# Edge products of a ViT tower as high and low parts, with the grey image made half an image earlier

## Chip, cores and metric

The kernel runs on one NeuronCore of one Trainium2 chip. The metric is the device time of one launch, in microseconds (us). Engines are named as in the profile: PE is TensorE (PEld its weight loads), DVE VectorE, ACT ScalarE, POOL GpSimd, SP SyncE, which here only issues DMAs (its rows are marked SPq).

## The reference

Sixteen images of 3 x 256 x 256 become token rows by an edge filter; one attention with 16 heads and a window of 128, one causal attention with 16 query and 4 key heads, and a mixture of 8 experts with 2 chosen per token follow. What matters here is the first step:

```python
gray = jnp.einsum('bchw,c->bhw', x, w)[:, None]
edges = jax.lax.conv_general_dilated(gray, scharr, window_strides=(1, 1), padding='SAME', ...)
edge = jnp.sqrt(jnp.square(edges)).sum(axis=1) / 2      # two filters, 3 x 3 each
h = jnp.concatenate([broadcast(cls_tok), edge], axis=1)
h = h + attention1(layernorm(h), W_qkv, W_out)
h = h + block2(layernorm(h), ...)                       # second attention and the experts
```

## The kernel before

**Images and turns.** Images are handled in pairs, slot s = 0 and 1. A turn is one pass of `run(...)` over one attention of one image: 8 head pairs p, each with scores s_p (rows of keys, for the maxima), transposed scores st_p (for the exponentials), and every second pair a product pv with the values and a turning mt_n of the row maxima. One image takes two turns. `BODY` holds four turns (two images) and is repeated `TURNS` = 6 times; `FIRST` (three turns and a start) comes before it, `LAST` after it, and then comes a phase in which the experts are computed tile by tile.

**Order.** Every engine walks the same list (`go_through`) and executes those stages that it has a share in. The list is written by hand: `run` puts the attention's own stages in order, and at "asides" 0 to 15 (two per head pair) it inserts stages of other images from small tables. In this text an odd turn is one that runs the first attention to its end (the 1st and 3rd of `BODY`, with tables `BACK` and `FRONT`), an even turn is the 2nd or 4th (tables `MIDDLE` and `EDGES`). In the first half of a turn (p = 0 to 3) the scores s4 to s7 of the turn's own attention are made, in the second half s0 to s3 of the next one. So a turn's `qst` and `kst` (turned queries and keys) have to be there in the middle of the turn before.

**The edge filter.** `gray` (DVE, 3 instructions) makes the grey image of one slot in an f32 tile of 128 rows x 2 x 258. The filter's vertical taps are banded matrices, the horizontal ones are shifts of the moving operand: for each of two filters f, `conv` does 3 matmuls 128x128 by 128x512 in f32 (`band`), and one with 6 rows of contraction (`edgew`, `halo`) for the rows that cross from one half of the image to the other. `halo` (SP) copies those rows with six DMAs of 1 KB each. ACT takes the absolute value, DVE sums (`sum1`). In an even turn the table `EDGES` has gray at aside 3, conv0 at 8, conv1 at 12, sum1 at 14.

**SP's list.** SP issues DMAs strictly in the list's order, and a wait for data holds all that stand behind it. Around the border from an odd to an even turn it has: the row maxima mt0 (L521, `qst<-mT`), the queries for the next first attention (`queries`, aside 15; L506 and four L509, after the odd turn's st7), the row maxima mt1 of the turn that has just begun (L521), its keys for the next first attention (`keys`, aside 0; four L515), in some turns the load of an image (L462), the halo (L489, L490), the row maxima mt2. st2 waits for the rows of mt1, st4 for those of mt2; s0 of the next attention waits for its queries and keys.

The tile types matter: `F32R` tiles (`qst`, `kst`, and the experts' `w13h`, `w13l`, `xT`) are multiplied in one pass each, f32 tiles give two MATMUL records per product.

## Time and profile before

| | |
|---|---|
| median of 3 runs | 1702.34 us (1700.65 to 1703.93) |
| the profiled execution's own time | 1701.2 us |
| its span, first to last instruction | 1699.6 us |
| mean granted clock of TensorE | 0.939 of full |
| PE busy | 1401.3 us (82%) |
| DVE busy | 881.2 us (52%) |
| ACT busy | 543.0 us (32%) |

The span has three parts: a start with the class token and the first turns (to about 210 us), the body of turns (to about 1120 us, some 66.8 us per image), the end of the attention (to about 1237 us) and the experts (from about 1278 us). A busy share is a mean over all of them; what a microsecond on one engine is worth is read from the chain of waits in the part where it stands.

### The profile page before, as it was taken

The page shows a single profiled execution, that of the slowest core. Times are in us where ns is not written, and L with a number is a line of the kernel's source. Part 1 is how long each engine was busy: PE and PEld are TensorE (multiplying, and loading weights), DVE is VectorE, ACT ScalarE, POOL GpSimd, SP SyncE. Part 2 cuts the span into 40 slices and gives each one's busy share as a digit, 9 for nine tenths or more (in the row PEclk, how much of TensorE's full clock was granted, in tenths as well). Part 3 has the DMA queues.
Part 4 walks back from the last instruction along what each step waited for, and adds up shares of the span by engine and source line. Part 5 has one row for each costly group of instructions (what it writes and reads, how often), then busy time and mean ns, then how long its engine had stood idle before and what let it go on. Part 6 is the DMA issues. An engine that isn't in the chain of part 4 may idle for free.

```text
span 1699.6 us, 28730 instructions
## 1 busy us (share of the span) xinstructions
PE 1401.3 (82%) x9447; PEld 1056.1 (62%) x9448; DVE 881.2 (52%) x3126; ACT 543.0 (32%) x981; POOL 399.4 (23%) x552
## 2 busy tenths in 40 slices
PE   2576688898898988989988989885607999999994
PEld 0354466667567666666676676664406888888883
DVE  3333366667566666666675666663472333333331
ACT  0121233433334334334343343432242222222221
POOL 6000112121221121221212211211151333333332
PEclk9687899999999999999999999997658999999997
DMA  3222324225234333433342342321344223323224
GB/s 112 75 70 52 98 68 140 80 81 152 69 90 135 95 96 99 125 103 99 100 128 74 109 118 75 97 69 48 121 166 135 47 50 50 50 50 50 50 50 118
DMA packets 74721, 152.65 MB, mean 90 GB/s; under 512 B 14953, under 2 KB 53498, under 8 KB 70202
## 3 DMA queue, kind: packets, MB, share of 16 engines
q1 hardware_dynamic: 60314, 130.76, 26.7%
q0 software_dynamic: 14304, 20.53, 6.5%
q8 instruction: 63, 1.03, 0.3%
q14 instruction: 40, 0.33, 0.1%
HBM read 96.99 MB, written 56.27 MB: 90 GB/s over the span
## 4 chain that ended last, share of the span: by engine, by line
PE 57%; DVE 15%; DMA 10%; issue 5%; ACT 5%; SPq 4%; POOL 3%; POOLq 0%; DVEq 0%; ACTq 0%
PE bank L1114 6%; PE unit L1114 5%; PE bank L929 5%; PE bank L897 5%; DMA qst<-mT 4%; PE bank L979 4%; PE bank L919 3%; PE unit L1003 3%; PE unit L1129 3%; PE bank L1129 3%; PE bank L1016 3%; ACT prob L756 3%; SPq L509 3%; DVE mx L1320 3%; DMA qd<-qhl 2%
## 5 line engine op out<-in xcount | busy, mean ns | idle before, releaser
L756 ACT ACTIVATE prob<-unit 128x768 f32<-128x768 f32 x256 | 207.2, 809 | 170.8 <-PE unit L1006 163.4
L1004 PE MATMUL unit<-qst,kst 128*128 128x256 f32 x512 | 199.5, 419 | 0.0
L1003 PE MATMUL unit<-mask_t,identb 128*128 128x384 bf16 x512 | 172.6, 337 | 11.6 <-DMA qst<-mT 9.5
L1320 DVE TENSOR_REDUCE mx<-unit 128x2 f32<-128x512 f32 (+1 forms) x256 | 174.9, 683 | 4.3 <-PE unit L952 4.3
L941 PE MATMUL bank<-mask_s,identb 128*128 128x260 bf16 x256 | 73.4, 287 | 108.3 <-DVE mx L1316 68.5
L952 PE MATMUL unit<-kst,qst 128*128 128x256 f32 (+1 forms) x512 | 161.9, 375 | 0.0
L951 PE MATMUL unit<-mask_s,identb 128*128 128x256 bf16 (+1 forms) x512 | 140.3, 292 | 17.0 <-DVE mx L1320 10.4
L411 POOL TENSOR_TENSOR idle<-small 128x1 f32<-128x1 f32 x159 | 29.9, 188 | 430.4 <-DVE pos L1508 174.2
L979 PE MATMUL bank<-prob,v 128*17 128x256 f32 (+1 forms) x2048 | 111.3, 336 | 9.9 <-ACT prob L756 8.3
L897 PE MATMUL bank<-gray,band 128*128 128x512 f32 x192 | 91.3, 612 | 32.6 <-DVE gray L1285 32.6
L687 POOL DMA_INDIRECT acc<-yo,orow x72 | 112.6, 1564 | 11.8 <-issue 2.5
L1006 PE MATMUL unit<-qst,kst 128*128 128x128 f32 x512 | 114.5, 224 | 0.0
L945 PE MATMUL bank<-kst,qst 128*128 128x130 f32 x512 | 111.5, 301 | 0.0
L952 PEld LDWEIGHTS unit<-kst,qst 128*128 128x128 f32 x512 | 107.2, 209 | 0.0
L1316 DVE TENSOR_REDUCE mx<-bank 128x2 f32<-128x260 f32 x256 | 107.0, 418 | 0.0
L1004 PEld LDWEIGHTS unit<-qst,kst 128*128 128x128 f32 x512 | 102.6, 200 | 6.5 <-issue 3.9
L738 ACT ACTIVATE mT<-bank 8x256 f32<-8x256 f32 x128 | 46.8, 365 | 181.4 <-PE bank L962 181.3
L941 PEld LDWEIGHTS bank<-mask_s,identb 128*128 128x128 bf16 x256 | 25.4, 99 | 124.5 <-issue 59.9
L1114 PE MATMUL unit<-w13h,xT 128*128 x288 | 100.5, 410 | 1.1 <-DVE xT L1566 1.1
L1114 PE MATMUL bank<-w13h,xT 128*128 x288 | 100.6, 410 | 0.2
L1006 PEld LDWEIGHTS unit<-qst,kst 128*128 128x128 f32 x512 | 98.3, 192 | 0.0
L1315 DVE COPY scls<-bank 128x2 f32<-128x2 f32 x256 | 39.2, 153 | 101.7 <-PE bank L945 99.9
(257 smaller groups left out, 2881.3 us busy)
## 6 DMA issues: line engine op xcount, KB each, us to landing
qst<-qd SPq DMA_DIRECT2D x128, 256.0 KB
kst<-kd SPq DMA_DIRECT2D x64, 258.0 KB, 5.9
qd<-qhl SPq DMA_DIRECT2D x32, 512.0 KB, 2.8
xin<-in_x SPq DMA_DIRECT2D x32, 384.0 KB, 5.2
xt<-hs SPq DMA_DIRECT2D x72, 132.0 KB, 2.1
kd<-khl SPq DMA_DIRECT2D x16, 516.0 KB, 2.9
w13l<-in_w SPq DMA_DIRECT2D x4, 2048.0 KB, 14.1
kst<-kd SPq DMA_DIRECT2D x64, 64.5 KB, 3.1
```

Of the source, the lines that this page charges most:

```text
L687: pool.indirect_dma_start(out=acc, in_=yo[n][:], in_offset=None, compute_op=ALU.add, out_offset=bass.IndirectOffsetOnAxis(ap=orow[n][:, 0: ...
L756: act.activation(prob[p % 4][:], unit[1][:, :, 0:TC], ACT.Exp).then_inc(sem("exp"), 1)
L897: pe.matmul(gbank(i, s, f"conv{f}")[:], band[:, f, dx], z.gray[:, :, dx:dx + HW], start=(dx == 0), stop=False)
L945: ins = pe.matmul(near[:, u * QC:(u + 1) * QC], qst[a][:, n, 0:P], kst[a][:, key_place(n, a), 0:QC], start=False, stop=(u == 1))
L951: pe.matmul(bank[u][:, skip:KC], identb[:], mask_s[:, a, QC + skip:SC], start=True, stop=False)
L952: ins = pe.matmul(bank[u][:, skip:KC], qst[a][:, n, P:2 * P], kst[a][:, key_place(n, a), skip:KC], start=False, stop=True)
L979: ins = pe.matmul(bank[5][32 * j:32 * j + HD + 1, c + t * P:c + 2 * P], z.v[a][:, t, h // rep], w[:, t * 2 * P:2 * P + t * P], start=(t == ...
L1003: pe.matmul(o[:, 0:TC], identb[:], mask_t[:, a], start=True, stop=False)
L1004: pe.matmul(o[:, 0:2 * P], kst[a][:, key_place(n, a), 2:P + 2], qst[a][:, n], start=False, stop=False)
L1006: ins = pe.matmul(o[:, 2 * P:TC], kst[a][:, key_place(n, a), P + 2:KC], qst[a][:, n, P:2 * P], start=False, stop=True)
L1114: ins = pe.matmul(bank[2 + 2 * n + half][:], xT[n][:, part, k * P:(k + 1) * P], w[:, k, bass.ds(e, 1), half * FFN:(half + 1) * FFN], start ...
L1320: dve.tensor_reduce(z.mx[:, 1, heads], far[:, :, skip:KC], AX.X, ALU.max).then_inc(sem("max"), 1)
```

## The change

The grey image and the filter matrices are each split in a high part (rounded to `F32R`) and a low part (the difference, rounded). Each f32 product becomes three F32R products: high by high, low matrix by high image, high matrix by low image. The halo product becomes one F32R product over 70 rows: rows 0 to 5, 32 to 37 and 64 to 69 hold the three combinations. The grey image `gray_raw`, its parts `gray_h`, `gray_l` and `halo_rows` are now one tile for both slots. ACT makes `gray_h` (one copy), DVE `gray_l` (one subtraction). In the body the grey image moves from aside 3 of the even turn to aside 12 of the odd turn ahead of it, its parts to 14 and 15, with the halo's DMAs at `gray_l`. One image load moves from the 1st to the 4th turn of `BODY`. Several stage names are split (qk1 in q1, lq1, k1, lk1 and so on), with the same order on each engine.

```diff
-        EDGES = {3: ["gray"], 8: ["conv0"], 12: ["conv1"], 14: ["sum1"]}
+        EDGES = {8: ["conv0"], 12: ["conv1"], 14: ["sum1"]}
+        IMAGE = {12: ["gray"], 14: ["gray_h"], 15: ["gray_l"]}
+        LATE_IMAGE = {13: ["gray"], 14: ["gray_h"], 15: ["gray_l"]}
...
-                 + run(None, (1, 1, 0), None, [(1, 0, MIDDLE), (2, 0, THIRD_FRONT), (1, 0, FETCH[1]), (2, 0, QUERIES[0])])
+                 + run(None, (1, 1, 0), None, [(1, 0, MIDDLE), (2, 0, THIRD_FRONT), (2, 1, LATE_IMAGE), (1, 0, FETCH[1]),
+                                               (2, 0, QUERIES[0])])
...
         BODY = (run((0, 0, 1), (1, 0, 0), (0, 1, 1),
-                    [(0, 1, KEYS[1]), (2, 0, LOAD), (0, 0, BACK), (1, 1, FRONT), (1, 1, QUERIES[0])])
+                    [(0, 1, KEYS[1]), (0, 0, BACK), (1, 1, FRONT), (2, 0, IMAGE), (1, 1, QUERIES[0])])
...
                 + run((0, 1, 1), (1, 1, 0), (1, 0, 1),
-                      [(1, 0, KEYS[1]), (0, 1, BACK), (2, 0, FRONT), (2, 0, QUERIES[0])])
+                      [(1, 0, KEYS[1]), (0, 1, BACK), (2, 0, FRONT), (2, 1, IMAGE), (2, 0, QUERIES[0])])
                 + run((1, 1, 0), (1, 0, 1), (2, 0, 0),
-                      [(2, 0, KEYS[0]), (1, 1, MIDDLE), (2, 1, EDGES), (1, 1, QUERIES[1])]))
+                      [(2, 0, KEYS[0]), (3, 0, LOAD), (1, 1, MIDDLE), (2, 1, EDGES), (1, 1, QUERIES[1])]))
...
             def halo(i, s):
                 sp.wait_ge(sem("gray"), i * 2 + s + 1)
-                for dx in range(3):
-                    sp.dma_start(z.halo[dx:dx + 1, 1], z.gray[P - 1:P, 0, dx:dx + HW]).then_inc(sem(f"halo{s}"), 16)
-                    sp.dma_start(z.halo[3 + dx:4 + dx, 0], z.gray[0:1, 1, dx:dx + HW]).then_inc(sem(f"halo{s}"), 16)
+                for row, part in ((0, gray_h), (32, gray_h), (64, gray_l)):
+                    sp.dma_start(halo_rows[row:row + 3, 1].bitcast(F32), three(part[P - 1:P, 0, :].bitcast(F32)))\
+                        .then_inc(sem(f"halo{s}"), 16)
+                    sp.dma_start(halo_rows[row + 3:row + 6, 0].bitcast(F32), three(part[0:1, 1, :].bitcast(F32)))\
+                        .then_inc(sem(f"halo{s}"), 16)
...
+            def gray_high(i, s):
+                act.wait_ge(sem("gray_raw"), i * 2 + s + 1)
+                act.activation(gray_h[:], gray_raw[:], ACT.Copy).then_inc(sem("gray_high"), 1)
...
                 for dx in range(3):
-                    pe.matmul(gbank(i, s, f"conv{f}")[:], band[:, f, dx], z.gray[:, :, dx:dx + HW],
-                              start=(dx == 0), stop=False)
+                    for m, (w, part) in enumerate(((band_h, gray_h), (band_l, gray_h), (band_h, gray_l))):
+                        pe.matmul(gbank(i, s, f"conv{f}")[:], w[:, f, dx], part[:, :, dx:dx + HW],
+                                  start=(dx == 0 and m == 0), stop=False)
...
-                pe.matmul(gbank(i, s, f"conv{f}")[:], edgew[:, f], z.halo[:], start=False, stop=True)\
+                pe.matmul(gbank(i, s, f"conv{f}")[:], edgew[:, f], halo_rows[:], start=False, stop=True)\
...
+            def gray_low(i, s):
+                dve.wait_ge(sem("gray_high"), i * 2 + s + 1)
+                dve.tensor_tensor(gray_l[:], gray_raw[:], gray_h[:].bitcast(F32), ALU.subtract).then_inc(sem("gray"), 1)
```

How the change moves instructions shows best at three places. The first is SP at the border from an odd to an even turn of the body. Before, from the queries on (`qst<-qd` are the queries, `qst<-mT` the row maxima mt1 and `kst<-kd` the keys; `xin` is the image load):

```order
L506 DMA qst<-qst 2x4096 [waits st]
L509 DMA qst<-qd 16x4096 [waits qd01]
L509 DMA qst<-qd 16x4096 x3
L521 DMA qst<-mT 1x4x256 [waits bank6_read]
L521 DMA qst<-mT 1x4x256
L515 DMA kst<-kd 16x4128 [waits kd01]
L515 DMA kst<-kd 16x4128 x3
L462 DMA xin<-in_x 128x3x256 [waits gray]
L462 DMA xin<-in_x 128x3x256
L489 DMA halo<-gray 1x16x16 [waits gray]
```

SP at the same place after the change:

```order
L501 DMA halo<-gray_h 3x1x256 [waits gray]
L503 DMA halo<-gray_h 3x1x256
L501 DMA halo<-gray_h 3x1x256
L503 DMA halo<-gray_h 3x1x256
L501 DMA halo<-gray_l 3x1x256
L503 DMA halo<-gray_l 3x1x256
L520 DMA qst<-qst 2x4096 [waits st]
L523 DMA qst<-qd 16x4096 [waits qd01]
L523 DMA qst<-qd 16x4096 x3
L535 DMA qst<-mT 1x4x256 [waits bank6_read]
L535 DMA qst<-mT 1x4x256
L529 DMA kst<-kd 16x4128 [waits kd01]
```

The six halo DMAs, with their wait for the finished grey parts, stood behind the queries, the row maxima and the keys; they now stand ahead of all three.

The second place is DVE in the last two head pairs of the odd turn. Before, the maxima of s2 (`mx<-unit`) are followed at once by the ranks of the router (`ew` to `pos`) and the maxima of s3:

```order
L1319 COPY scls<-unit 128x2 [waits s]
L1320 TENSOR_REDUCE mx<-unit 128x2
L1482 TENSOR_SCALAR ew<-ew 128x2 [waits etop]
L1484 RECIPROCAL row<-ew 128x2 [waits vector_own]
...
L1508 CAST pos<-posf 128x4 [waits vector_own]
L1315 COPY scls<-bank 128x2 [waits s]
```

DVE at the same place after the change, to the first maxima of the even turn:

```order
L1351 TENSOR_REDUCE mx<-unit 128x2
L1307 TENSOR_SCALAR gray_raw<-xin 128x2x256 [waits xin0]
L1309 SCALAR_TENSOR_TENSOR gray_raw<-xin,gray_raw 128x2x256 [waits vector_own]
L1312 SCALAR_TENSOR_TENSOR gray_raw<-xin,gray_raw 128x2x256 [waits vector_own]
L1516 TENSOR_SCALAR ew<-ew 128x2 [waits etop]
...
L1542 CAST pos<-posf 128x4 [waits vector_own]
L1346 COPY scls<-bank 128x2 [waits s]
...
L1361 SCALAR_TENSOR_TENSOR nm<-mx,nm 128x2x4 [waits vector_own]
L1317 TENSOR_TENSOR gray_l<-gray_raw,gray_h 128x516 [waits gray_high]
```

The three instructions of the grey image come between the maxima of s2 and the ranks, and the low part comes after the maxima of s3 and their negation (`nm`).

The third place is PE at conv0 of an even turn. Before, `x3` are the three f32 products (two records each in the trace):

```order
L962 MATMUL bank<-ident,nm 8x128 x2
L897 MATMUL bank<-gray,band 128x512 x3
L901 MATMUL bank<-halo,edgew 128x512
L1003 MATMUL unit<-mask_t,identb 128x384
L1004 MATMUL unit<-qst,kst 128x256
```

PE at the same place after the change (the left-out rows repeat the three products for the other two shifts):

```order
L983 MATMUL bank<-ident,nm 8x128 x2
L918 MATMUL bank<-gray_h,band_h 128x512
L918 MATMUL bank<-gray_h,band_l 128x512
L918 MATMUL bank<-gray_l,band_h 128x512
...
L922 MATMUL bank<-halo,edgew 128x512
L1024 MATMUL unit<-mask_t,identb 128x384
```

Nothing else moves on PE there: st4 stands behind conv0 as before.

## Rows read from the trace of the kernel before

**Rows 1.** The page: busy time of the engines, share of the span, instructions
```profile
PE 1401.3 (82%) x9447; PEld 1056.1 (62%) x9448; DVE 881.2 (52%) x3126; ACT 543.0 (32%) x981; POOL 399.4 (23%) x552
```

**Rows 2.** PE in order of time at conv0 (start, us, idle before)
```profile
561.61 2.74 PE L897 MATMUL bank<-gray,band 128*128 128x512 f32 x6
564.28 1.12 PE L901 MATMUL bank<-halo,edgew 6*128 6x512 f32 x2
565.33 0.34 PE L1003 MATMUL unit<-mask_t,identb 128*128 128x384 bf16 x1
```

**Rows 3.** PE and its weight loads in order of time, experts' F32R products
```profile
1400.35 0.49 PE L1114 MATMUL bank<-w13h,xT 128*128 x1
1400.67 0.39 PE L1114 MATMUL bank<-w13l,xT 128*128 x1
...
1402.98 0.40 PE L1114 MATMUL bank<-w13h,xT 128*128 x1
...
1400.68 0.42 PEld L1114 LDWEIGHTS bank<-w13h,xT 128*128 128x128 f32 x2
```

**Rows 4.** The chain of waits in order of time, an odd turn's end
```profile
411.70 0.54 SPq L506
...
415.02 0.65 SPq L521
...
418.22 7.87 DMA kst<-kd
```

**Rows 5.** PE in order of time behind that chain
```profile
420.57 0.34 PE L1003 MATMUL unit<-mask_t,identb 128*128 128x384 bf16 x1
...
426.18 0.27 PE L941 MATMUL bank<-mask_s,identb 128*128 128x260 bf16 x1 [1.32 <-DMA kst<-kd]
```

**Rows 6.** SP's DMA issues in order of time, same place, later image
```profile
612.18 0.54 SPq L506 DMA_DIRECT2D qst<-qst  x1
...
616.36 1.32 SPq L521 DMA_DIRECT2D qst<-mT  x2
...
621.18 0.54 SPq L489 DMA_DIRECT2D halo<-gray  x1
...
624.92 1.28 SPq L521 DMA_DIRECT2D qst<-mT  x2
```

**Rows 7.** PE in order of time, st2 of that turn
```profile
621.42 0.34 PE L1003 MATMUL unit<-mask_t,identb 128*128 128x384 bf16 x1 [0.25 <-DMA qst<-mT]
```

**Rows 8.** DVE in order of time, around the same border
```profile
609.30 0.16 DVE L1482 TENSOR_SCALAR ew<-ew 128x2 f32<-128x2 f32 x1
...
610.53 0.17 DVE L1490 TENSOR_TENSOR rk<-bank,counts 128x16 f32<-128x16 f32 x1 [0.60 <-PE bank L1070]
...
613.20 0.17 DVE L1330 SCALAR_TENSOR_TENSOR nm<-mx,nm 128x8 fp32r<-128x8 f32 x1
...
619.27 0.43 DVE L1280 TENSOR_SCALAR gray<-xin 128x512 f32<-128x512 f32 x1
...
621.07 0.15 DVE L1315 COPY scls<-bank 128x2 f32<-128x2 f32 x1
```

**Rows 9.** Groups by line and shape: nearest to the new split (mean ns)
```profile
L1362 DVE TENSOR_TENSOR hf<-hf,tmpf 128x512 f32<-128x512 f32 x16 | 11.3, 705 | 16.0 <-ACT tmpf L733 16.0
```

**Rows 10.** PE in order of time, first instruction after an idle stretch
```profile
1124.02 0.31 PE L941 MATMUL bank<-mask_s,identb 128*128 128x260 bf16 x1 [1.87 <-DVE mx L1316]
...
1290.15 1.12 PE L1122 MATMUL bank<-ident,sg 128*128 128x128 f32 x4 [4.68 <-DMA w2s<-in_w]
```

**Rows 11.** Stretches of 2 us behind them (PEclk third from the end)
```profile
1124.00:1126.00 2.00, 1.98 (x15) 1.36 (x19) 1.97 (x10) 0.00 (x0) 0.04 (x1) 0.53 0.38 131
...
1292.00:1294.00 2.00, 2.00 (x6) 1.59 (x5) 0.00 (x0) 0.00 (x0) 0.00 (x0) 0.50 0.00 0
```

**Rows 12.** SP and PE in order of time, last fetch before the body
```profile
196.09 0.55 SPq L506 DMA_DIRECT2D qst<-qst  x1
...
205.73 0.38 PE L941 MATMUL bank<-mask_s,identb 128*128 128x260 bf16 x1 [8.85 <-issue]
```

More of the change, by code:

```diff
@@ L38 @@
 MT += MT % 2
-GAP = 640
+GAP = 1472
 EPAIRS = (MT - 4) // 2
@@ L208, in vit_tower @@
         kst.append(sb(A, "kst1", [P, NKV, KC], F32R))
+        gray_raw = sb(A, "gray_raw", [P, NT, HW + 2])
+        gray_h = sb(A, "gray_h", [P, NT, HW + 2], F32R)
+        gray_l = sb(A, "gray_l", [P, NT, HW + 2], F32R)
+        halo_rows = sb(A, "halo", [70, NT, HW], F32R)
         yf = sb(A, "yf", [P, NT, D])
@@ L305, in run @@
             return mixed
-        FIRST = ([(1, 0, x) for x in ("gray", "cls_norm", "conv0", "cls_turn", "conv1", "cls_qkv", "sum1", "norm1",
-                                      "cls_keys", "tr_y1", "qk1", "queries0", "keys0", "v1", "cls_rest")]
+        FIRST = ([(1, 0, x) for x in ("gray", "gray_h", "gray_l", "cls_norm", "conv0", "cls_turn", "conv1", "cls_qkv", "sum1", "norm1",
+                                      "cls_keys", "tr_y1", "q1", "lq1", "k1", "lk1", "queries0", "keys0", "v1", "cls_rest")]
                  + lead((1, 0, 0))
@@ L326, in vit_tower @@
         TURNS = ITERS - 2
-        USES = {"conv0": ["conv0"], "conv1": ["conv1"], "tr_y1": ["tr_y1"], "qk1": ["q1", "k1"], "v1": ["v1"],
+        USES = {"conv0": ["conv0"], "conv1": ["conv1"], "tr_y1": ["tr_y1"], "q1": ["q1"], "k1": ["k1"], "v1": ["v1"],
                 "tr_o1": ["tr_o1"], "out1": ["out1"], "tr_y2": ["tr_y2"],
@@ L363, in steps @@
                 for ahead, s, stage in part.order:
-                    if stage in stages:
+                    if stage in stages and (i + ahead) * 2 + s < B:
                         stages[stage](i + ahead if ahead else i, s)
@@ L479, in _, with three @@
                 for side in range(2):
-                    dst = edgew[3 * side:3 * side + 3, f, (P - 1) * side:(P - 1) * side + 1]
-                    sp.dma_start(dst, scharr[f, 0, 2 * side, :].unsqueeze(1)).then_inc(sem("edgew"), 16)
+                    for row in range(3 * side, 70, 32):
+                        dst = edgew_raw[row:row + 3, f, (P - 1) * side:(P - 1) * side + 1]
+                        sp.dma_start(dst, scharr[f, 0, 2 * side, :].unsqueeze(1)).then_inc(sem("edgew"), 16)
             load(0, 1)
             sp.wait_ge(sem("cleared"), CLEARED_FRONT)
+            def three(row):
+                return bass.AP(row.tensor, row.offset, [list(row.ap[0]), [1, 3], [1, HW]])
             def halo(i, s):
-                z = slots[s]
                 sp.wait_ge(sem("gray"), i * 2 + s + 1)
-                for dx in range(3):
-                    sp.dma_start(z.halo[dx:dx + 1, 1], z.gray[P - 1:P, 0, dx:dx + HW]).then_inc(sem(f"halo{s}"), 16)
-                    sp.dma_start(z.halo[3 + dx:4 + dx, 0], z.gray[0:1, 1, dx:dx + HW]).then_inc(sem(f"halo{s}"), 16)
+                for row, part in ((0, gray_h), (32, gray_h), (64, gray_l)):
[3 more added lines that the diff above has]
+                        .then_inc(sem(f"halo{s}"), 16)
             def store(i, s, a):
@@ L541, in _ @@
                              for a in range(2) for n in range(QUADS)}
[L542 to L543 removed]
+            go_through(sp, {"scatter": gate_up_weights, "load": load, "gray_l": halo, "xn": residual,
+                            "lk1": lambda i, s: store(i, s, 0), "low2": lambda i, s: store(i, s, 1),
                             "queries0": lambda i, s: queries(i, s, 0), "queries1": lambda i, s: queries(i, s, 1),
@@ L792, in _ @@
             share = {"cls_turn": lambda i, s: class_turned(), "cls_rest": lambda i, s: class_rest(),
-                     "conv0": lambda i, s: edges(i, s, 0), "conv1": lambda i, s: edges(i, s, 1), "qk1": high1, "v1": values1, "qkv2": rows2, "qk2": high2, "lgt": second_share}
+                     "gray_h": gray_high,
+                     "conv0": lambda i, s: edges(i, s, 0), "conv1": lambda i, s: edges(i, s, 1), "q1": high_q1, "k1": high_k1, "v1": values1, "qkv2": rows2, "qk2": high2, "choose": second_share}
             for g in ("tr_y1", "tr_o1", "tr_y2", "tr_o2", "tr_x"):
```

82 lines of the change are left out of this document (44 added, 38 removed).

## The prediction, made before the changed kernel was run

> **What bounds the kernel now.** I read the page first, for the engines' shares [rows 1]: PE is busy for 82% of the span, DVE for 52%. That makes PE the first suspect, but its share is a mean over a body of turns and a phase of experts, so the second view was the chain of waits in one border from an odd to an even turn, and the third the order of time of each engine there. In the chain the reader is to see that SP's list stands on it: from the queries' first DMA at 411.70 through the row maxima at 415.02 to the keys, whose last DMA is issued at 418.22 and lands 7.87 us later [rows 4]. PE then waits 1.32 us for it, at 426.18 [rows 5]. At the same border of a later image the row maxima go out at 616.36, only when the queries' DMAs are through, and st2 waits 0.25 us for them [rows 6, 7]. So in the first half of an even turn PE and SP are level: whatever makes either later makes the turn later. Around conv0 it is PE itself: product follows product without an idle stretch, and the first instruction of st4 starts when the halo product is issued [rows 2].
>
> **What the products give back.** Before, one filter takes from 561.61 to the start of st4 at 565.33, which is 3.72 us [rows 2]. After, it is ten F32R products of 512 columns. The experts do exactly such products, from 1400.67 to 1402.98 ten steps, which is 0.231 us each, with the first step 0.32 [rows 3]: 0.32 + 9 x 0.231 = 2.40 us. One filter gets 1.32 us shorter, an image 2.64. Bounds: 2.2 (every step at 0.26) to 2.9 (no longer first step). In an even turn both filters lie on the path, conv0 ahead of st4 and its exponential, conv1 ahead of the turned queries that go out by SP; DVE, POOL and ACT have done what stands behind a filter before it ends, so I count the 2.64 whole.
>
> A rule speaks against this term. In this row the weight load of 0.42 us for two products begins at 1400.68, inside the product that runs from 1400.67, so loads lie under products [rows 3]. The Trainium skill (TensorE: Matmul & The Clock Gate, Part 3: Packing small matmuls) says that a weight load overlaps a running matmul only when the two use different row groups; here all use all 128 rows. By that rule the ten loads would add to the filter and the term would change its sign; the result is the last rival below.
>
> **What SP's new order costs.** The body has 12 such borders (6 passes of two images). Before, the queries go out at 612.18, as soon as st7 is done. After, the six halo DMAs stand ahead, and they wait for `gray_l`. When is that made? DVE now makes the grey image after the maxima of s2, at 609.30; that takes from 619.27 to 621.07, 1.80 us [rows 8]. The ranks, the maxima of s3 and their negation, which end at 613.37 before, move by that, less the 0.60 us for which DVE waits for the router's product before [rows 8]: to about 614.5. The parts cost 0.70 us each at most, as the sum of two tiles of 512 columns does [rows 9]; `gray_h` on ACT lies under the ranks, `gray_l` on DVE comes behind them. So `gray_l` is ready near 615.1, 2.9 us after the queries went out before. DVE's own lateness there (1.2 us for s3, hence s4) reaches PE but stays ahead of st2, where SP's is larger. Then the six DMAs: 621.18 to 624.92 before, 3.74 us [rows 6]. The new ones move three rows each with one issue; between 2.5 us (0.41 each, as fast as the shorter issues of this list) and 4.0. I take 3.74, since the same queue issued the same count. Queries, row maxima and keys all go out 2.9 + 3.74 = 6.6 us later.
>
> Who waits for them: st2 for the row maxima of mt1, behind it the output product, the sum, and s0 of the next attention for the keys. The slack before is 0 to 0.8 us (0.25 of waiting in one turn, none in the other; there the keys were waited for). The even turn is therefore 6.1 to 6.6 us late at s0, 6.4 taken. What is taken away at aside 3 (grey image and halo in the even turn) gives nothing: DVE was in time there, and the row maxima mt2 behind the halo, at 624.92, are needed only after conv0 [rows 6].
>
> PE stands still for about 5 us then: it would come to st2 1.2 us later than before, the rows come 6.1 to 6.4 later. What that does to its clock is seen at two places. After an idle stretch of 1.87 us the granted clock is 0.53 in the next 2 us; after one of 4.68 us it is still 0.50 in the stretch that begins 2 us after the restart [rows 10, 11], that is 1.2 GHz instead of 2.4. If the body's PE work goes at half speed for some 4 us, 2 us are lost, part of it under waits for DVE. Bounds 0 and 2.2; I take 1.1.
>
> **The sum.** An even turn: + 6.4 + 1.1 - 2.64 = + 4.9 us. Twelve of them: + 58. Outside the body: image 0 waits for the split of the matrices and of the grey image (about 2.3 us of DVE copies, estimated from 0.70 per 512 columns [rows 9] for two times 768, and 0.7 + 0.7 for the image) and gains less in its two filters, + 2.7; image 1 is held by its halo as before, 0; images 2 and 3 give 2.64 each, - 5.3; and in the last turn before the body the halo of image 3 stands ahead of the queries that go out at 196.09 and for which PE idles until 205.73 [rows 12]: + 4.1 (0.3 for `gray_l`, 3.74 for the DMAs). Together + 1.5, between - 3 and + 6. The experts' phase is not touched. The profiled execution took 1701.2 us, within 0.1% of the median of 1702.34: + 60 gives 1761, or 1762 against the median.
>
> **The rivals.** *SP's lateness is absorbed, and the kernel is faster.* If the rows and keys had slack that the trace does not show, or the halo's DMAs cost next to nothing, only the products count: 12 x 2.64 + 5.3 - 2.7 = 34 us, 1668. It decides at a lateness of 2.6 us per border. Against it: the row maxima were already late by 0.25 us and the keys by 1.32 [rows 5, 7], and `gray_l` alone is 2.9 us behind. Chance 0.06.
>
> *Gain and stall balance.* Cheap halo issues (2.5), `gray_l` earlier (2.3, ranks pushed less), 0.8 of slack, and a clock that stays: 4.0 - 2.64 = 1.4 per border, + 17: 1705 to 1722. Chance 0.14; a quarter of it within 0.2%.
>
> *The lateness as forecast, with or without the clock's share.* 1722 to 1785, chance 0.70; most likely 1762.
>
> *More goes wrong at the same place.* The row maxima mt2 now stand behind keys and an image load in every even turn; if st4 waits for them 1 us, or the clock stays down through conv0, a border costs 7 us: 12 x 7 + 1.5 = 86, 1788. Chance 0.07.
>
> *Weight loads stand in the open.* A filter is then 10 x (0.231 + 0.19) = 4.2 us, 0.5 longer than before, an image 1.0 longer: 12 x (7.5 + 1.0) + 8 = 110, 1811. (0.19 is one load of the row's pair beyond its overlap.) Against it stands the row of the experts. By the skill's rule above this is what would come; the trace disagrees with it. Chance 0.03.
>
> **How the numbers follow.** 0.2% (3.4 us) is about what a measurement of this kernel can tell from no change. Faster holds the first rival and a little of the second: 0.07. Same: 0.05. Slower: 0.88. The range leaves out 0.1 on each side: at the low end the absorbed case and the cheaper half of the balanced one, at the high end what lies beyond 1788. 1716 to 1788.
>
> **What would show it.** In the changed kernel's trace: ten products per filter, about 0.23 us apart; at each even turn's start six halo issues ahead of the queries, starting some 3 us after st7 ends; an idle stretch of PE of 4 to 5.5 us ahead of the first `mask_t` product of st2, put down to the DMA of `qst<-mT`, in 12 turns; behind it a granted clock below 1; in the chain SP's lines of halo, queries and rows in every even turn. The steps fall if the PE waits for `qst<-mT` stay below 2 us each (SP's lateness hidden), if the products are more than 0.26 us apart (the gain), or if the clock stays at 1.00 behind the stall (the clock's share). The number is wrong above all if `gray_l` or the new halo DMAs take another time than the old rows say, since every microsecond there counts twelve times.

## The result, and the profile after

The changed kernel takes 1763.24 us (median of 4, 1761.16 to 1766.88), the kernel before 1701.49 us beside it (median of 4, 1697.52 to 1703.93): a ratio of 1.0367, 95% interval 1.0341 to 1.0394. It is 62 us slower; forecast were 60. The profiled execution took 1761.16 us, its span is 1759.3 us and the mean granted clock 0.927 (before 0.939).

The page of the changed kernel, busy times as in [rows 1]:

```profile
PE 1375.1 (78%) x9511; PEld 1086.5 (62%) x9512; DVE 890.8 (51%) x3146; ACT 553.2 (31%) x997; POOL 402.0 (23%) x550
```

PE has 26.2 us less work and yet takes longer: its share fell from 82 to 78%. The waits of PE in the body (from 200 to 1150 us of the span; us in total, times, longest) say where the time is. First the kernel before, then the changed one:

```profile
PE unit L1003 <- DMA qst<-mT: 9.5, 15, 1.0
...
PE unit L1024 <- DMA qst<-mT: 72.6, 25, 5.9
```

This is the wait of `st` for the row maxima: 72.6 us in 25 waits, the longest 5.9, where it was 9.5 us in 15. Twelve of the 25, ahead of st2 at the twelve borders, hold 63.9 us. PE's waits for DVE's maxima (`mx`) grew much less, from 65.0 to 72.2 us. Where the rows' lateness comes from is seen on SP, whose issues at one border from an odd to an even turn are these (compare [rows 6]):

```profile
642.98 0.71 SPq L501 DMA_DIRECT2D halo<-gray_h  x1
...
646.47 0.63 SPq L503 DMA_DIRECT2D halo<-gray_l  x1
647.14 0.54 SPq L520 DMA_DIRECT2D qst<-qst  x1
647.72 2.42 SPq L523 DMA_DIRECT2D qst<-qd  x4
650.19 1.32 SPq L535 DMA_DIRECT2D qst<-mT  x2
651.55 2.42 SPq L529 DMA_DIRECT2D kst<-kd  x4
```

The six halo issues start at 642.98 and the queries go out behind them at 647.14. What held the first of them is on DVE (compare [rows 8]):

```profile
637.19 0.42 DVE L1307 TENSOR_SCALAR gray_raw<-xin 128x512 f32<-128x512 f32 x1
...
639.52 0.17 DVE L1524 TENSOR_TENSOR rk<-bank,counts 128x16 f32<-128x16 f32 x1
...
642.26 0.69 DVE L1317 TENSOR_TENSOR gray_l<-gray_raw,gray_h 128x516 fp32r<-128x516 f32 x1
```

`gray_l` ends at 642.95, 0.03 us ahead of the first issue. PE at the same border (compare [rows 2, 5, 7]); the first line is the last product of st7 in the kernel before, the second the same product after:

```profile
611.93 0.22 PE L1006 MATMUL unit<-qst,kst 128*128 128x128 f32 x1
...
639.82 0.22 PE L1027 MATMUL unit<-qst,kst 128*128 128x128 f32 x1
641.13 0.28 PE L962 MATMUL bank<-mask_s,identb 128*128 128x260 bf16 x1 [1.09 <-DVE mx L1347]
...
655.47 0.50 PE L1024 MATMUL unit<-mask_t,identb 128*128 128x384 bf16 x1 [5.30 <-DMA qst<-mT]
...
656.75 3.42 PE L950 MATMUL bank<-w_out,yT 128*128 128x256 f32 x8
...
662.72 0.27 PE L962 MATMUL bank<-mask_s,identb 128*128 128x260 bf16 x1 [1.06 <-DVE mx L1347]
...
664.78 0.48 PE L918 MATMUL bank<-gray_h,band_h 128*128 128x512 f32 x1
665.10 0.39 PE L918 MATMUL bank<-gray_h,band_l 128*128 128x512 f32 x1
...
667.20 0.34 PE L1024 MATMUL unit<-mask_t,identb 128*128 128x384 bf16 x1
```

PE stands still for 5.30 us ahead of st2, as in all twelve borders (5.1 to 5.9 us), and the output product behind it takes 3.42 us where a later one in the same trace takes 1.94. The chain of waits ends on the same DMA (start, us):

```profile
650.89 4.53 DMA qst<-mT
```

At this border the chain names not SP's issues ahead of it but ACT's `yT`, which ends at 650.81. That releaser is inferred, and the times speak against it: the first of the two row issues began at 650.19, directly behind the queries', and the pair takes 1.32 us as in [rows 6]. Where no `yT` stands near, in the version "grey early" below, the chain does run through halo, queries and rows.

The granted clock there (stretches of 2 us; PEclk is the third figure from the end):

```profile
651.00:653.00 2.00, 0.00 (x0) 0.00 (x0) 0.00 (x0) 0.00 (x0) 0.00 (x0) 0.98 1.20 262
653.00:655.00 2.00, 0.00 (x0) 0.00 (x0) 0.00 (x0) 0.00 (x0) 0.00 (x0) 0.50 1.02 227
655.00:657.00 2.00, 1.53 (x7) 1.53 (x8) 0.00 (x0) 0.01 (x1) 0.00 (x0) 0.50 0.84 173
657.00:659.00 2.00, 2.00 (x6) 1.55 (x6) 0.00 (x0) 0.80 (x1) 0.00 (x0) 0.50 0.85 185
659.00:661.00 2.00, 2.00 (x13) 1.67 (x12) 0.75 (x2) 0.00 (x0) 0.00 (x0) 0.82 1.12 329
```

It falls to 0.50, that is 1.2 GHz, while PE stands still, and stays there until about 660, some 4.3 us into the work.

**A measure for the body.** The start of conv0 in the first and in the last even turn of the trace lie 12 borders apart. Before these are 228.07 and 1029.08, so one image takes (1029.08 - 228.07) / 12 = 66.75 us; after, 232.39 and 1095.48, so 71.92: + 5.17 per border, 62.1 in all. Up to the first conv0 it is 4.3 us more, from the last one to the end 6.7 us less (670.5 before, 663.8 after). All versions below are read with the same measure.

Each image's time can be cut in four by the start of instructions of PE. Means over the twelve borders, us:

| | before | changed | difference |
|---|---|---|---|
| conv0 to the last product of st7 (holds both filters) | 50.02 | 47.33 | - 2.69 |
| from there to st2 (holds the stall) | 9.28 | 15.67 | + 6.39 |
| st2 to s7, behind the output product | 2.59 | 4.14 | + 1.55 |
| s7 to the next conv0 | 4.86 | 4.79 | - 0.07 |

The third row is the same work on either side: its 1.55 us are what the half clock takes there.

### The profile page after: what moved, and what is told of

It is laid out like the page before. It is cut to its first block, busy times and chain, and to the rows that moved or that the text cites. A ratio compares the mean times of both kernels' runs of the same rounds, so it can differ in the third digit from the quotient of the medians.

```text
span 1759.3 us, 28886 instructions
## 1 busy us (share of the span) xinstructions
PE 1375.1 (78%) x9511; PEld 1086.5 (62%) x9512; DVE 890.8 (51%) x3146; ACT 553.2 (31%) x997; POOL 402.0 (23%) x550
## 4 chain that ended last, share of the span: by engine, by line
PE 52%; DVE 17%; DMA 12%; ACT 5%; issue 5%; SPq 4%; POOL 3%; POOLq 0%; DVEq 0%; ACTq 0%
DMA qst<-mT 6%; PE bank L950 6%; PE bank L1137 5%; PE unit L1137 5%; PE bank L1000 4%; PE bank L918 4%; PE bank L940 3%; DVE mx L1351 3%; PE unit L1152 3%; PE unit L1024 3%; PE bank L1152 3%; ACT prob L774 3%; PE bank L1037 3%; DMA qd<-qhl 2%; SPq L523 2%
## 5 line engine op out<-in xcount | busy, mean ns | idle before, releaser
L1024 PE MATMUL unit<-mask_t,identb 128*128 128x384 bf16 x512 | 176.2, 344 | 75.9 <-DMA qst<-mT 73.9
L1025 PE MATMUL unit<-qst,kst 128*128 128x256 f32 x512 | 205.1, 429 | 0.0
L1024 PEld LDWEIGHTS unit<-mask_t,identb 128*128 128x128 bf16 x512 | 51.5, 101 | 100.2 <-DMA qst<-mT 80.7
L1025 PEld LDWEIGHTS unit<-qst,kst 128*128 128x128 f32 x512 | 105.2, 205 | 6.2 <-issue 3.6
L1027 PEld LDWEIGHTS unit<-qst,kst 128*128 128x128 f32 x512 | 101.3, 198 | 0.0
L1605 DVE TENSOR_TENSOR sg<-sg,bank 128x512 f32<-128x512 f32 x36 | 24.7, 687 | 124.7 <-ACT sg L845 124.7
```

The costliest lines, as they stand in the source:

```text
L1024: pe.matmul(o[:, 0:TC], identb[:], mask_t[:, a], start=True, stop=False)
L1025: pe.matmul(o[:, 0:2 * P], kst[a][:, key_place(n, a), 2:P + 2], qst[a][:, n], start=False, stop=False)
L1027: ins = pe.matmul(o[:, 2 * P:TC], kst[a][:, key_place(n, a), P + 2:KC], qst[a][:, n, P:2 * P], start=False, stop=True)
```

## The experiments

Theory: the body loses because the halo's DMAs, and the low part that they wait for, stand in SP's list ahead of queries, row maxima and keys, and because PE's long stall costs its clock; the products alone gain 2.64 us per image. Main rivals: DVE's work on the grey image in the odd turn is the cause, or the split products bring nothing on the path. The ratios of the table are to the kernel before run beside each version (medians from 1699.12 to 1703.92 us); the last two columns are of one trace of each.

| version | us (median) | ratio to before, 95% interval | first and last conv0 | us per border |
|---|---|---|---|---|
| before | 1701.49 | 1 | 228.07, 1029.08 | 66.75 |
| changed | 1763.24 | 1.0367, 1.0341 to 1.0394 | 232.39, 1095.48 | 71.92 |
| halo late | 1675.67 | 0.9872, 0.9843 to 0.9901 | 231.53, 1009.58 | 64.84 |
| products only | 1683.48 | 0.9924, 0.9898 to 0.9950 | 229.49, 1013.71 | 65.35 |
| order only | 1738.87 | 1.0252, 1.0218 to 1.0286 | 231.74, 1067.61 | 69.66 |
| halo before keys | 1705.33 | 1.0036, 1.0017 to 1.0056 | 230.37, 1039.39 | 67.42 |
| grey early | 1724.21 | 1.0134, 1.0083 to 1.0184 | 233.83, 1054.80 | 68.41 |
| halo twice | 1836.51 | 1.0791, 1.0738 to 1.0845 | 253.40, 1168.71 | 76.28 |
| fill, all turns | 1762.42 | 1.0350, 1.0299 to 1.0400 | 240.46, 1082.55 | 70.17 |
| grey early, halo late | 1665.39 | 0.9775, 0.9726 to 0.9824 | 230.62, 997.23 | 63.88 |
| fill, body only | 1743.72 | 1.0232, 1.0207 to 1.0257 | 235.81, 1078.51 | 70.23 |
| that order, old products | 1699.37 | 0.9983, 0.9966 to 0.9999 | 225.56, 1028.06 | 66.88 |
| products only, low part early | 1666.69 | 0.9785, 0.9760 to 0.9810 | 226.13, 995.22 | 64.09 |

### Halo late

```diff
-        EDGES = {8: ["conv0"], 12: ["conv1"], 14: ["sum1"]}
+        EDGES = {3: ["halo"], 8: ["conv0"], 12: ["conv1"], 14: ["sum1"]}
...
-            go_through(sp, {"scatter": gate_up_weights, "load": load, "gray_l": halo, "xn": residual,
+            go_through(sp, {"scatter": gate_up_weights, "load": load, "halo": halo, "xn": residual,
```

> The changed kernel with one edit: the six halo DMAs are issued at aside 3 of the even turn, behind the queries, the row maxima mt1 and the keys, and ahead of the row maxima mt2, where the kernel before had its own. The grey image and its parts stay in the odd turn, the products stay split. Theory (the queries, row maxima and keys behind the halo in SP's list are what costs): the stall ahead of st2 goes, and what is left is the filters' 2.64 us per image: 12 x 2.64 + 5.3 - 2.7 = 34 us under the kernel before, about 1667 us, between 1655 and 1682. Rival 1 (DVE's work on the grey image in the odd turn is what makes the even turn late, the DMAs are hidden): stays above 1740. Rival 2 (the split products bring nothing on the path): about 1702.

1675.67 us. This edit takes 87.6 us off the changed kernel (1763.24 - 1675.67), and the rivals fall at once: with the grey image where it was and the same products, moving six DMA issues turns a kernel 3.7% slower into one 1.3% faster. A border takes 64.84 us, which is 1.91 less than before and not 2.64. Its PE rows show why:

```profile
603.38 0.28 PE L962 MATMUL bank<-mask_s,identb 128*128 128x260 bf16 x1 [1.09 <-DVE mx L1347]
```

This is s4, the first scores of the even turn, behind st7. It waits 1.09 us for the maxima of s3, which DVE makes behind the grey image and the ranks. The kernel before has no wait there. In the changed kernel it stands too (641.13, above), hidden behind SP's larger lateness.

### Products only

```diff
-        EDGES = {8: ["conv0"], 12: ["conv1"], 14: ["sum1"]}
+        EDGES = {3: ["gray"], 4: ["gray_h"], 5: ["gray_l"], 8: ["conv0"], 12: ["conv1"], 14: ["sum1"]}
```

Against the changed kernel this undoes the moved image, its halo and its loads.

> The split products alone, on the order of the kernel before: grey image, high part and low part are made at asides 3, 4 and 5 of the even turn, the halo DMAs go out behind them, and the image loads stand where they stood. Theory: nothing is ahead of the queries, rows and keys, so about 34 us under the kernel before, 1667 us, between 1655 and 1682, and level with the version whose halo DMAs alone are late, within 10 us. Rival 1 (the image work in the odd turn costs by itself): this one is faster than that version by over 1 us per border, 12 us or more. Rival 2 (the products bring nothing, or their weight loads stand in the open): 1702 to 1712.

1683.48 us, 1.5 over the upper end. The products gain on the path (the second rival falls), but a border is only 1.40 us shorter. PE waits 1.67 us for the maxima ahead of s0 of the next turn where it was 1.06, since `gray_l` on DVE now stands ahead of them, and up to 0.3 us for the halo. So both places for the low part, in the odd turn or at aside 5 of the even one, cost some of the gain.

### Order only

```diff
-        EDGES = {3: ["gray"], 8: ["conv0"], 12: ["conv1"], 14: ["sum1"]}
+        IMAGE = {12: ["gray"], 15: ["halo"]}
...
+        EDGES = {8: ["conv0"], 12: ["conv1"], 14: ["sum1"]}
```

Against the kernel before, with its loads moved as in the change.

> The new order alone, with the products of the kernel before: the grey image is made at aside 12 of the odd turn and the halo DMAs go out at its aside 15, ahead of the queries; there is no high and no low part; the image loads are moved as in the changed kernel. Theory: the changed kernel lost 61.7 us net; with the 2.64 us of the filters added back that is 7.7 us per border. Here the low part need not be waited for (0.7 to 1.4 us), so 6.3 to 7.0 us per border times 12, and about 4 outside the body: 80 to 88 us above the kernel before, 1781 to 1790; range 1770 to 1797. Rival (the split products cost, not the order): below 1740.

1738.87 us: slower as the theory has it, but by 2.91 us per border and not 6.3 to 7.0. Half of my expectation was wrong. SP and PE rows:

```profile
630.22 1.21 SPq L523 DMA_DIRECT2D qst<-mT  x2
631.47 0.55 SPq L491 DMA_DIRECT2D halo<-gray  x1
...
635.22 0.56 SPq L508 DMA_DIRECT2D qst<-qst  x1
```

```profile
644.18 0.34 PE L1005 MATMUL unit<-mask_t,identb 128*128 128x384 bf16 x1 [1.81 <-DMA qst<-mT]
```

```profile
644.10:646.10 2.00, 1.92 (x12) 1.79 (x13) 0.00 (x0) 0.81 (x1) 0.00 (x0) 1.00 0.77 194
```

Without a low part the halo goes out 0.04 us behind the row maxima ahead of it, while st7 is still being made. The stall is 1.8 us and the clock behind it stays at 1.00. I had taken 0.7 to 1.4 us for the low part's absence. It is 3.7 us (the first halo issue stands 0.56 us ahead of the last product of st7 here, 3.17 behind it in the changed kernel, both in the mean), and nearly all of the clock's share with it: st2 to s7 takes 2.69 us in the mean. At two of the twelve borders the clock fell all the same, behind stalls of 1.88 and 2.03 us:

```profile
365.07 0.34 PE L1005 MATMUL unit<-mask_t,identb 128*128 128x384 bf16 x1 [2.03 <-DMA qst<-mT]
...
367.00:369.00 2.00, 2.00 (x8) 1.46 (x6) 0.17 (x1) 0.00 (x0) 0.00 (x0) 0.50 0.84 167
```

### Halo before keys

```diff
+        EDGES0 = {0: ["halo"]}
...
-                      [(1, 1, KEYS[0]), (2, 1, LOAD), (1, 0, MIDDLE), (2, 0, EDGES), (1, 0, QUERIES[1])])
+                      [(2, 0, EDGES0), (1, 1, KEYS[0]), (2, 1, LOAD), (1, 0, MIDDLE), (2, 0, EDGES), (1, 0, QUERIES[1])])
```

> The changed kernel with the halo DMAs at aside 0 of the even turn: behind the queries and the row maxima mt1, ahead of the keys alone. Theory (every entry of SP's list behind the halo is late, and the keys have little slack): st2 waits for its row maxima as little as before, and the keys come 4.2 us late, of which 0 to 1 us is slack, with about 1 us for the clock: + 4.2 - 0.5 + 1 - 2.64 = + 2 us per border, 1726 us, range 1705 to 1745. Rival (only the row maxima matter, the keys have slack enough): as the version with the halo behind both, near 1667.

1705.33 us, at the low end. A border is 2.58 us longer than with the halo behind the keys (67.42 - 64.84), for 4.2 us of lateness. The wait is now ahead of s0 of the next attention, for the keys and no longer for the rows:

```profile
PE bank L963 <- DMA kst<-kd: 35.2, 13, 3.6
PE unit L1025 <- DMA qst<-mT: 8.9, 14, 1.1
```

PE's wait ahead of s0 is 2.3 to 3.6 us at the twelve borders, and the clock behind it falls to half here too, as at the border where it waited 2.42 us, at 631.92:

```profile
634.00:636.00 2.00, 2.00 (x10) 1.60 (x7) 0.93 (x2) 1.00 (x3) 0.77 (x2) 0.50 0.00 0
```

Of the 2.58 us, s0 comes 1.72 later in the mean (against s7), and the other 0.86 lie in the work behind it. The keys go out 4.1 us later, so they had some 2.4 us of slack, more than the 0 to 1 that I had given them; the rival that they have enough falls too.

### Grey early

```diff
-        IMAGE = {12: ["gray"], 14: ["gray_h"], 15: ["gray_l"]}
+        IMAGE = {4: ["gray"], 5: ["gray_h"], 6: ["gray_l"], 15: ["halo"]}
```

> The changed kernel with the grey image, its high and its low part at asides 4, 5 and 6 of the odd turn instead of 12, 14 and 15; the six halo DMAs stay at aside 15, ahead of the queries. The wait for the low part goes, the six issues stay. From the version that has the new order with the old products: it loses 2.8 us per border (69.6 against 66.8), its stall ahead of st2 is 1.5 to 1.8 us and the clock stays at 1.00. Theory (the low part's lateness makes the stall long, and the long stall costs the clock): + 2.8 + 0.4 (a halo block of 4.16 instead of 3.75) - 2.64 (filters) = + 0.6 us per border or less, with 2 to 6 outside the body: 1709 us, range 1690 to 1725. Rival (the six issues ahead of the queries cost by themselves, wherever the low part is): 1735 or more.

1724.21 us, just inside the range and far from the middle of it. A border takes 68.41 us: 3.51 less than in the changed kernel for the image work moved away, and 1.66 more than before. The stall ahead of st2:

```profile
636.67 0.50 PE L1024 MATMUL unit<-mask_t,identb 128*128 128x384 bf16 x1 [2.93 <-DMA qst<-mT]
```

```profile
636.60:638.60 2.00, 1.93 (x8) 1.85 (x9) 0.00 (x0) 0.41 (x1) 0.00 (x0) 0.51 1.02 223
```

It is 2.93 us, where I had put it from the 1.8 of the version above: this version doesn't wait 1.09 us for DVE at s4, so PE comes to st2 earlier and stands still longer, and its halo block is 0.4 us longer. And behind 2.93 us the clock is at half. So it is not the low part's lateness alone that costs the clock: the six issues are enough, at ten of the twelve borders. At the other two it stayed at full, behind stalls of 2.97 and 3.10 us:

```profile
774.80 0.34 PE L1024 MATMUL unit<-mask_t,identb 128*128 128x384 bf16 x1 [3.10 <-DMA qst<-mT]
...
774.80:776.80 2.00, 2.00 (x12) 1.87 (x13) 0.00 (x0) 0.81 (x1) 0.00 (x0) 1.00 0.96 206
```

The chain of waits at the border of 636.67 runs through SP's list:

```profile
627.40 0.63 SPq L503
...
628.07 0.54 SPq L520
...
631.12 0.66 SPq L535
...
631.83 4.79 DMA qst<-mT
```

### Halo twice

```diff
+                for row, part in ((0, gray_h), (32, gray_h), (64, gray_l)):
+                    sp.dma_start(halo_more[row:row + 3, 1].bitcast(F32), three(part[P - 1:P, 0, :].bitcast(F32)))\
+                        .then_inc(sem(f"halo{s}"), 16)
...
-                    pe.wait_ge(sem(f"halo{s}"), 16 * 6 * (i + 1))
+                    pe.wait_ge(sem(f"halo{s}"), 16 * 12 * (i + 1))
```

> The changed kernel with twelve halo DMAs instead of six, the second six from the same parts into a tile of their own that nothing reads, in the same place of SP's list. Theory (SP's lateness is paid in full): six more issues take 4.2 us in each of 12 borders and in the last turn before the body, 13 x 4.2 = 55 us over the changed kernel's 1763: 1818 us, range 1805 to 1835, with a stall of 9.5 us ahead of st2. Rival (the lateness is the low part's alone, and the DMAs lie beside other work): below 1790.

1836.51 us, 1.5 over the upper end, 73.3 over the changed kernel. A border grows by 4.36 us (76.28 - 71.92) for six more issues of 4.2 us in all, and the stall reads

```profile
624.96 0.50 PE L1030 MATMUL unit<-mask_t,identb 128*128 128x384 bf16 x1 [9.51 <-DMA qst<-mT]
```

as expected, 4.2 over 5.3. What I missed is before the body: the first conv0 comes 21.0 us later (253.40 against 232.39), not 4.2, since the images ahead of the body have their halo blocks there too.

### Fill, in all turns and in the body alone

```diff
+                if p == 2 and a == 1:
+                    wait_met(pe, sem("exp"), units + p)
+                    for n in range(30):
+                        pe.matmul(bank[2][:, 0:TC], identb[:], mask_t[:, a], start=True, stop=True)
```

> The changed kernel with 30 further bf16 products of 384 columns, identity by mask, into the bank that st2 is about to overwrite, ahead of PE's wait for the row maxima in every turn on the second attention pair, st2 alone. They fill some 4.8 of the 5.3 us in which PE stands still, and change no result. Theory (behind the stall the granted clock is 0.50 for about 5 us, and 2 us are lost by it on the path): the clock stays at 1.00 and the border is 2.0 us shorter, 12 x 2.0 = 24 us under the changed kernel: 1739 us, range 1733 to 1752. Rival 1 (the half clock lies under waits for DVE and costs nothing): 1763. Rival 2 (the products overshoot the wait): above 1763.

1762.42 us: no gain in the total, which speaks for the first rival. But a border is 1.75 us shorter (70.17 against 71.92), 21.0 in all. It was spent outside. The fill also stands in three turns that have no stall (in the trace at 228.34, at 1138.95 and at 1200.58), about 5 us each, and the stretch from the last fetch of queries to the end was longer by 5.7 us (1762.6 - 1239.30 against 1759.3 - 1241.73), in which the clock differs from version to version (see "Outside the body" below). So one more run, with the condition `and at[0] is body` added:

> The kernel with the 30 filling products, now only in the even turns of the body, where PE stands still; the three turns outside the body in which they cost 5 us each are without them. The interval from one conv0 to the next fell from 71.92 to 70.17 us with the fill, and the gain was spent outside the body. Theory (the half clock behind the stall costs 1.75 us per border): 12 x 1.75 = 21 us under the changed kernel's 1763, 1742 us, range 1736 to 1750, with 70.2 us from conv0 to conv0. Rival (the clock's loss returns elsewhere): 1757 or more.

1743.72 us, with 70.23 us per border; the rival falls. Rows at one border, and the clock at the next:

```profile
574.05 5.04 PE L1021 MATMUL unit<-mask_t,identb 128*128 128x384 bf16 x30
...
579.41 0.34 PE L1028 MATMUL unit<-mask_t,identb 128*128 128x384 bf16 x1 [0.32 <-DMA qst<-mT]
```

```profile
650.00:652.00 2.00, 2.00 (x13) 1.70 (x12) 0.00 (x0) 0.81 (x1) 0.00 (x0) 1.00 0.98 215
```

At the next border st2 starts at 649.47: PE works through the stall and beyond it at 1.00. The halo's DMAs are as in the changed kernel and so is the lateness of the rows: from the product ahead of the stall to st2 it takes 5.9 us in the mean in both. From st2 to s7 it takes 2.48 us where it was 4.14, so 1.7 us per border are the clock's alone.

### Grey early, halo late

```diff
-        IMAGE = {12: ["gray"], 14: ["gray_h"], 15: ["gray_l"]}
+        IMAGE = {4: ["gray"], 5: ["gray_h"], 8: ["gray_l"]}
...
-                    [(0, 1, KEYS[1]), (0, 0, BACK), (1, 1, FRONT), (2, 0, IMAGE), (1, 1, QUERIES[0])])
+                    [(0, 1, KEYS[1]), (2, 0, IMAGE), (0, 0, BACK), (1, 1, FRONT), (1, 1, QUERIES[0])])
```

Against the version with the halo late; the third turn of `BODY` is changed likewise.

> The version with the halo DMAs at aside 3 of the even turn, and the grey image moved from asides 12, 14 and 15 of the odd turn to asides 4, 5 and 8, ahead of the other steps there, where DVE stands still 3.45 us for the output product and 2.25 us for ACT. In the version with the late halo PE waits 1.09 us for the maxima of s3 in each odd turn, where the kernel before waits for none. Theory (the grey image on DVE ahead of these maxima is why that version gains 23 instead of 34 us): 12 x 1.1 = 13 us less than its 1676, 1663 us, range 1655 to 1670. Rival (the missing 11 us lie elsewhere, in the parts' making or the second stage of copies before the body): 1672 to 1680.

1665.39 us, 2.25% under the kernel before (95% interval 1.7 to 2.7): it beats both kernels. DVE at its new place:

```profile
574.53 0.42 DVE L1307 TENSOR_SCALAR gray_raw<-xin 128x512 f32<-128x512 f32 x1
...
577.81 0.69 DVE L1467 TENSOR_TENSOR y<-y,bank 128x512 f32<-128x512 f32 x1 [1.41 <-PE bank L950]
```

DVE still waits 1.41 us for the output product behind the grey image, so the image is free there. The wait of 1.09 us at s4 is gone, and the border is 0.96 us shorter than with the halo late alone.

### That order, with the old products

> The best order found (grey image at aside 4 of the odd turn, halo DMAs at aside 3 of the even turn) with the products of the kernel before: six f32 products and the halo product in f32, no high and low part. Theory (the split products are worth their 2.64 us per image on the path, and the order is nearly neutral): conv0 to conv0 in 63.9 + 2.64 = 66.5 us, against 66.75 before, and 1696 to 1701 us in all. Rival 1 (the order is what gains, the products little): 1665 to 1680. Rival 2 (early loads or the early grey image cost, and the products gain more than their length): above 1710.

Its edit is that of the version before put on the order-only version: `IMAGE = {4: ["gray"]}` and `EDGES = {3: ["halo"], ...}`. 1699.37 us, 66.88 us per border. The order is worth nothing by itself (66.75 before); with it the split products are worth 3.0 us per border, 2.64 expected.

### Products only, low part early

```diff
-        EDGES = {3: ["gray"], 4: ["gray_h"], 5: ["gray_l"], 8: ["conv0"], 12: ["conv1"], 14: ["sum1"]}
+        EDGES = {3: ["gray"], 4: ["gray_h", "gray_l"], 8: ["conv0"], 12: ["conv1"], 14: ["sum1"]}
```

Against products only.

> The version with the split products on the order of the kernel before, and the low part moved from aside 5 to aside 4 of the even turn. There it stood behind the sum of the output product, ahead of the maxima that the next turn's s0 waits for: PE waited 1.67 us for them instead of 1.06, and the halo product 0.3 us for the last DMA. Theory (DVE's 0.7 us ahead of these maxima is what this version lacks): 65.35 - 0.6 - 0.3 = 64.5 us from conv0 to conv0, 10 us under its 1683: 1673 us, range 1667 to 1680. Rival (the sum of the output product is pushed instead, or ACT's high part costs): 1681 or more.

1666.69 us, slightly under its range. One place in a table gives 1.26 us per border. The low part now runs while DVE would wait for the output product:

```profile
603.28 0.70 DVE L1317 TENSOR_TENSOR gray_l<-gray_raw,gray_h 128x516 fp32r<-128x516 f32 x1
604.96 0.69 DVE L1416 TENSOR_TENSOR h<-hf,bank 128x512 f32<-128x512 f32 x1 [0.99 <-PE bank L950]
```

A border is 2.66 us shorter than before: the filters' 2.64, with the image, halo and loads where they always were. The intervals of this version and of the one with the early grey image overlap; which is faster isn't told by these runs.

## Why the prediction held, and where it missed

The forecast of 1762 us met 1763.24, and its mechanism is the one that the runs show. That the number fits to 1 us is partly luck: the body cost 4 us more than forecast and the rest 4 us less. By its steps:

**PE and SP are level at the even turn's start.** Right. Doubling the halo adds its whole length (4.36 us for 4.2), taking it away from there gives 7.1 us per border (71.92 - 64.84). Most st2 of the kernel before wait for no rows; the slack that these had is 0.3 us, see below.

**The filter: 3.72 us to 2.40.** Measured 664.78 to 667.20, 2.42 us. The 2.64 us per image lie whole on the path: 2.66 in products only with the low part early. (The upper bound of 2.9 that the forecast gives is 2.8 by its own rows: twice 3.72 less ten steps of 0.231.)

**The weight loads.** They lie under the products. The products follow each other 0.23 us apart while each load takes 0.19:

```profile
665.33 0.19 PEld L918 LDWEIGHTS bank<-gray_h,band_h 128*128 128x128 f32 x1
665.57 0.19 PEld L918 LDWEIGHTS bank<-gray_h,band_l 128*128 128x128 f32 x1
```

The rule of the Trainium skill (TensorE: Matmul & The Clock Gate, Part 3: Packing small matmuls) that a load overlaps only beside a product on other row groups would have made the filter longer. Here nine of the ten products use all 128 rows, and the measurement decides against it. The same part of the Trainium skill, in the paragraph on the reorder window, also lets a load into a background weight buffer go ahead of running products; the trace fits that, without showing the buffer itself.

**The low part is ready 2.9 us after the queries went out before.** Against the last product of st7 (611.93 before, 639.82 after) the first halo issue comes at 3.16 us and the queries' came at 0.25 ([rows 6]): 2.91. Right.

**The six DMAs: 3.74 us.** Mis-sized: 4.16 (642.98 to 647.14). Each new issue takes 0.63 to 0.71 us where the old ones took 0.54 to 0.59.

**Queries, row maxima and keys all 6.6 us late.** Right for rows and keys, over the twelve borders: in the mean the queries go out 7.33 us behind the last product of st7 where it was 0.25, the row maxima 10.40 where it was 3.71, the keys 11.77 where it was 5.08. That is 7.1, 6.7 and 6.7 us late. The halo block's extra 0.4 is nearly taken back because the four queries' issues took 2.83 us in the mean before and 2.44 after. The border of [rows 6], from which the forecast was read, is one of two odd ones. SP's four queries' issues there and at the next image's border:

```profile
612.76 3.55 SPq L509 DMA_DIRECT2D qst<-qd  x4
...
679.80 2.68 SPq L509 DMA_DIRECT2D qst<-qd  x4
```

Ten of twelve borders have 2.5 to 2.7 us, two 3.55 and 3.66. Read from [rows 6] alone, row maxima and keys would be only 5.9 us late.

**The even turn 6.4 us late.** Right: st2 starts 15.67 us behind the last product of st7 where it was 9.28, 6.39 later, within 6.1 to 6.6. The difference to the rows' 6.7 is their slack, 0.3 us.

**PE stands still for about 5 us.** 5.1 to 5.9, in 12 turns.

**The clock's share: 1.1 us.** Mis-sized: 1.55 by the traces of before and after, 1.7 by the fill, against an upper bound of 2.2. I had laid part of it under waits for DVE. There is little such cover: at the border shown the output product alone takes 1.5 us longer, and st2, that product, its sum on DVE and s0 follow each other on the chain. That an idle stretch of this kind brings the half clock is the trace's; the Trainium skill (TensorE: Matmul & The Clock Gate, Part 1: The HAM clock gate) has it that the throttled state is the default and activity releases it, and the windows agree, with 0.50 from 653 to about 660.

**DVE's own lateness stays hidden.** Right for the changed kernel, and shown: once the halo is late it comes out, 1.09 us at s4, worth 0.96 per border.

**What is taken away at aside 3 gives nothing.** For the grey image right within 0.2 us: 66.88 against 66.75 with the old products. In that version the halo stays at aside 3, so what the halo's absence there gives is not shown by itself.

**The sum.** A border + 4.9 forecast, + 5.17 measured. In the forecast's own terms the means are + 6.39 (6.4 forecast) + 1.55 (1.1) - 2.69 (2.64) and - 0.07 for the rest. By versions they are: - 2.87 for products and order at their best (63.88 - 66.75), + 4.53 for the halo ahead of the queries (68.41 - 63.88), + 3.51 for the image work at asides 12 to 15 (71.92 - 68.41), which holds the low part's lateness. Most of the clock's share is in the 4.53: st2 to s7 takes 2.53, 3.85 and 4.14 us in the three versions. The three add to 5.17 because they are differences of one row of versions; each holds waits that the others hide.

**Outside the body: + 1.5.** Mis-sized: - 2.4. The start is as forecast: + 2.7 for image 0, - 2.6 for image 2 and + 4.1 for the last fetch make + 4.2, and the first conv0 comes 4.3 us later. The end was 6.7 us shorter, of which 2.6 are the last image's filters. For the rest the runs show no cause in the change. From the last fetch of queries to the router's product the same instructions took 57.8 us before and 51.3 after (1178.92 to 1236.75; 1241.73 to 1293.06), and from there to the end 462.9 and 466.2. The granted clock in the first of these was 0.50 in one and 0.90 in the other over like stretches:

```profile
1210.00:1220.00 10.00, 6.91 (x52) 4.91 (x41) 1.91 (x10) 2.22 (x3) 4.15 (x5) 0.50 0.15 54
```

```profile
1273.00:1283.00 10.00, 5.73 (x39) 3.67 (x37) 1.93 (x5) 2.00 (x3) 4.06 (x5) 0.90 0.33 107
```

The first is the kernel before, the second the changed one. The other versions gave 51.3 to 58.6 us for it, and the one with the old products, whose instructions there are those of the kernel before, 52.0. Why it comes out one way or the other isn't settled. So the profiled executions came out 60.0 us apart (1761.16 - 1701.2) where 60 were forecast, with 4 us more in the body (62.1 against 58) and 4 less outside it (- 2.4 against + 1.5). That these two cancel is luck.

**The signs.** Most were seen; two of the twelve stalls, 5.64 and 5.94 us, are over the 5.5 that was given, and one sign is missing. The chain of waits was to show SP's lines of halo, queries and rows in every even turn; the changed kernel's shows the DMA of the rows with ACT's `yT` ahead of it, as said above.

**The rivals.** That SP's lateness is absorbed, that gain and stall balance, and that weight loads stand in the open are all refuted by the changed kernel's own trace. The border at 7 us was too much: st4 doesn't wait for its row maxima.

## What to carry to other kernels

A gain on the busiest engine is real only if what the change needs is not queued ahead of what that engine waits for: here 2.6 us per image were won and 7.8 lost, 5.2 net, by the place of six DMA issues and of what they wait for in a queue that works in order. Read such a queue at every repetition of the place, not at one: of twelve borders the one taken was one of two that differ by 0.9 us. When work is moved to an earlier place, look for the gap of the engine that does it (here DVE's wait for the output product) and for the first place at which the result is wanted, and send it there, not ahead. A long stall on PE costs again what the half clock takes from the work behind it (1.6 to 1.7 us after 5.3 here); add that to the price.

## What the runs showed of the hardware

- Idle time and the clock at one place of the program, ahead of st2, twelve borders each. Behind 1.4 to 2.0 us (order only) the granted clock stayed at 1.00 ten times and fell to 0.50 twice, behind 1.88 and 2.03. Behind 2.9 to 3.6 us (grey early) it fell ten times and stayed twice, behind 2.97 and 3.10. Behind 5.1 to 5.9 us (changed) it was low every time: st2 to s7 took 3.8 to 4.8 us against 2.5. [rows 10, 11] has 0.53 behind an idle stretch of 1.87 us. So idle time alone doesn't settle it: stalls of like length went either way in the same kernel, in order only even two of 1.88 us.
- Filling the stall with 30 products that nothing reads gave back 1.7 us per border. As a cure it is far behind moving the DMAs (1743.7 against 1675.7 us).
- A DMA issue that gathers three rows of one partition into three partitions takes 0.63 to 0.71 us of SP's list, one row 0.54 to 0.59, both with nothing to wait for.
